# Two routed-expert layers: routing computed together with the shared expert, router logits made in the norm, and the last layer's results stored at token rows

### What does this kernel compute?

```python
# layer 0: 64 experts, top 2, and a shared expert
scores = h @ gate_w.T                                   # (1250, 64)
top, which = top_k(scores, 2)
share = 2.5 * sigmoid(top) / sum(sigmoid(top))          # 0 beyond an expert's 1024 places
routed = sum over q of share[q] * (silu(h @ w1[e]) * (h @ w3[e])) @ w2[e],  e = which[q]
x = x + routed + (silu(h @ sw1) * (h @ sw3)) @ sw2

# layer 1: 16 experts, top 1, each with int(1.2 * 1250 / 16) = 93 places
p = softmax(h @ switch_w.T + switch_b)
e, share = argmax(p), max(p)
y = (h @ expert_w[e].T + expert_b[e]) if the token has a place, else h
out = x + y * share
```

### What does the change do?

Routing, shared hidden layer and shared output become one block: TensorE works through the 20 hidden jobs, VectorE puts pieces of the routing between its first ten jobs, and the token list is read during the output tiles. Intermediate routing tiles use the space of the normed rows, so VectorE first waits until those are stored. The first three gathers of token rows for the experts are issued in this block. Both routers' logits are matmuls inside the norms, one tile behind the transposes, with gate weights loaded earlier; the norms no longer wait for their stores. In the last layer the norm stores its rows twice, the second copy into the result tensor, GpSimd scatters each expert's results over it at the tokens' rows through four buffers (two before), and the combine reads that tensor in order and has no copy under a mask. The first eight expert weights of the last layer are all loaded in the block of the linear layer instead of from the block before. The output weights of `stage_irreps_out` are loaded during the edge stage, and its bias is added tile by tile. Cut to its core, outer indentation removed:

```diff
-if xn_dram is not None:
-    for t in range(0, TILES, 2):
+for t in range(0, TILES, 2):
+    for dram in copies:
         sp.wait_ge(normed, t + 2)
         for part in PARTS:
-            sp.dma_start(tiles_of(xn_dram)[part, t:t + 2, :], xn[part, t:t + 2, :]).then_inc(saved, 16)
-    sp.wait_ge(saved, 32 * (TILES // 2))
+            sp.dma_start(tiles_of(dram)[part, t:t + 2, :], xn[part, t:t + 2, :]).then_inc(stored, 16)
...
+    if logits is not None and t >= 1:
+        if t == 1:
+            pe.wait_ge(logits.gate.loaded, 16)
+        pe.wait_ge(kept, t)
+        logits.add(pe, xT, t - 1)
+if logits is not None:
+    pe.wait_ge(kept, TILES)
+    logits.add(pe, xT, TILES - 1).then_inc(logits.scored, 1)
...
+def add(self, pe, xT, t):
+    col = (t % self.per) * self.experts
+    for c in range(KD):
+        last = pe.matmul(self.out[0:P, t // self.per, col:col + self.experts], xT[:, c, t * P:(t + 1) * P],
+                         self.gate.tensors[0][:, c, :], start=(c == 0), stop=(c == KD - 1))
+    return last
...
+w_next.load(sp, (w["L0_gnn_W_o0"], w["L0_gnn_W_o1"], row(w["L0_gnn_b_o0"], P)))
...
     sp.dma_start(x[part, :, :], tiles_of(x_dram)[part, :, :]).then_inc(loaded, 16)
-sp.dma_start(o0[:, :], w["L0_gnn_W_o0"]).then_inc(loaded, 16)
-sp.dma_start(o1[:, :], w["L0_gnn_W_o1"]).then_inc(loaded, 16)
-sp.dma_start(b_o0[:, :], row(w["L0_gnn_b_o0"], P)).then_inc(loaded, 16)
...
 def _(dve):
-    dve.wait_ge(loaded, 80)
+    dve.wait_ge(loaded, 32)
+    dve.wait_ge(weights.loaded, 48)
     for t in range(TILES):
         dve.wait_ge(filled, t + 1)
         dve.tensor_tensor(x[:, t, 0:MUL], x[:, t, 0:MUL], outp[0:P, t % 2, 0:MUL], ALU.add)
         v = x[:, t, MUL:D].rearrange("p (u m) -> p m u", m=3)
         dve.tensor_tensor(v, v, outp[0:P, t % 2, MUL:D].rearrange("p (m u) -> p m u", m=3),
                           ALU.add).then_inc(added, 1)
-    dve.wait_ge(added, TILES)
-    for t in range(TILES):
+        dve.wait_ge(added, t + 1)
         dve.tensor_tensor(x[:, t, 0:MUL], x[:, t, 0:MUL], b_o0[:, :], ALU.add).then_inc(biased, 1)
     dve.wait_ge(biased, TILES)
...
+def stage_route_and_shared(nc, k, w, xT, x, room, routing, hidden_w, out_w, stored, ring, slots, weights, weight_rows, token_rows,
+                           tokens_dram, fetched):
...
             ap=slots[:, t, q:q + 1], axis=0), in_=token[:, t, q:q + 1], in_offset=None).then_inc(scattered, 16)
-pool.wait_ge(scattered, 16 * 2 * TILES)
+pool.wait_ge(filled, len(jobs))
+pool.memset(fetched.rows[:, :, :], 0.0).then_inc(zeroed, 1)
+pool.wait_ge(zeroed, 2)
+pool.wait_ge(listed_rows, 1)
+pool.wait_ge(stored, 32 * (TILES // 2))
+for n in range(3):
+    fetched.fetch(pool, n)
...
+def job(n):
+    q, c = jobs[n]
+    if n >= 2:
+        pe.wait_ge(used, n - 1)
+    for h, wt in enumerate((w1, w3)):
+        for r in range(KD):
+            last = pe.matmul(pair[:, n % 2, h * CH:(h + 1) * CH], wt[:, r, q * 128:(q + 1) * 128],
+                             xT[:, r, c * CH:(c + 1) * CH], start=(r == 0), stop=(r == KD - 1))
+    last.then_inc(filled, 1)
+pe.wait_ge(hidden_w.loaded, 32)
+for n in range(4):
+    job(n)
 pe.wait_ge(counted, 1)
...
               start=False, stop=True)
 pe.matmul(tot[:, 0:EXPERTS], k.ones[0:P, :], before[:, TILES, :], start=True, stop=True).then_inc(ranked, 1)
-pe.wait_ge(listed_in, 16)
-pe.transpose(tot[:, 128:128 + STEPS], listed[:, :], k.ident[0:STEPS, 0:STEPS]).then_inc(turned, 1)
+for n in range(4, len(jobs)):
+    job(n)
+pe.wait_ge(out_w.loaded, 16)
+pe.wait_ge(used, len(jobs))
+for t in range(TILES):
+    if t >= 2:
+        pe.wait_ge(added, t - 1)
+    for c in range(KD):
+        last = pe.matmul(lg[0:P, t % 2, :], hT[:, c, t * P:(t + 1) * P], w2[:, c, :],
+                         start=(c == 0), stop=(c == KD - 1))
+    last.then_inc(out_filled, 1)
+    if t == LISTED_AT:
+        pe.wait_ge(listed_in, 16)
+        pe.transpose(tot[:, 128:128 + STEPS], listed[:, :], k.ident[0:STEPS, 0:STEPS]).then_inc(turned, 1)
...
-act.wait_ge(exp_asked, 1)
-act.activation(sig[:, :, :], best[:, :, 0:2], ACT.Exp, scale=-1.0).then_inc(exped, 1)
+act.preload_act_table_set(EXP_LN)
+for n in range(len(jobs)):
+    act.wait_ge(filled, n + 1)
+    if n >= 2:
+        act.wait_ge(used, n - 1)
+    act.activation(e[:, n % 2, :], pair[:, n % 2, 0:CH], ACT.Exp, scale=-1.0).then_inc(exped, 1)
+    if n == 0:
+        act.wait_ge(exp_asked, 1)
+        act.activation(sig[:, :, :], best[:, :, 0:2], ACT.Exp, scale=-1.0).then_inc(sig_exped, 1)
...
+def job(n):
+    q, c = jobs[n]
+    dve.wait_ge(exped, n + 1)
+    g, out = e[:, n % 2, :], hT[:, q, c * CH:(c + 1) * CH]
+    link(dve.tensor_scalar(g, g, 1.0, None, ALU.add))
+    link(dve.reciprocal(g, g))
+    link(dve.tensor_tensor(out, pair[:, n % 2, 0:CH], g, ALU.mult))
+    dve.tensor_tensor(out, pair[:, n % 2, CH:2 * CH], out, ALU.mult).then_inc(used, 1)
+def choose():
+    dve.wait_ge(scored, 1)
+    dve.wait_ge(stored, 32 * (TILES // 2))
+    for h in range(2):
...
+choose()
+job(0)
+mark()
+job(1)
+counts()
+job(2)
+scores()
+job(3)
+bases()
+job(4)
+places()
+job(5)
+slots_of(0)
+slots_of(1)
+place_all()
+job(6)
+job(7)
+weigh()
+job(8)
+compare_tiles()
+job(9)
+overflow_rows()
+for n in range(10, len(jobs)):
+    job(n)
+for t in range(TILES):
+    dve.wait_ge(out_filled, t + 1)
+    dve.tensor_tensor(x[:, t, :], x[:, t, :], lg[0:P, t % 2, :], ALU.add).then_inc(added, 1)
+    if t == LISTED_AT + 2:
+        dve.wait_ge(turned, 1)
+        link(dve.tensor_copy(token_rows[:, 0, :], tot[:, 128:128 + STEPS]))
+        dve.tensor_single_scalar(token_rows[:, 1, :], token_rows[:, 0, :], 1,
+                                 ALU.logical_shift_right).then_inc(listed_rows, 1)
...
-pool.memset(xg[:, :, :], 0.0).then_inc(emptied, 1)
-pool.wait_ge(emptied, 1)
-for n in range(3):
-    fetch(n)
...
 @block.tensor
 def _(pe):
-    pe.wait_ge(loaded, 32)
-    for t in range(TILES):
-        for c in range(KD):
-            last = pe.matmul(lg[0:P, t * SWITCH:(t + 1) * SWITCH], xT[:, c, t * P:(t + 1) * P], gate[:, c, :],
...
 link(dve.tensor_scalar(keep[:, :], pos[:, :], float(SCAP), None, ALU.is_lt))
-link(dve.tensor_scalar(near[:, :], pos[:, :], float(SCAP - 1), None, ALU.min))
-link(dve.scalar_tensor_tensor(place[:, 0, :], best_f[:, :], 128.0, near[:, :], ALU.mult, ALU.add))
-link(dve.tensor_copy(gather_slots[:, :], place[:, 0, :]))
...
+def fetch(e):
     if e >= 4:
         pool.wait_ge(turned, e - 3)
     pool.indirect_dma_start(out=xg[:, e % 4, :], out_offset=None, in_=xn_dram,
-                            in_offset=bass.IndirectOffsetOnAxis(ap=token_rows[:, e:e + 1], axis=0)
-                            ).then_inc(x_in[e % 4], 16)
+                            in_offset=bass.IndirectOffsetOnAxis(ap=token_rows[:, e:e + 1], axis=0),
+                            bounds_check=N - 1, oob_is_err=False).then_inc(x_in[e % 4], 16)
+def store(e):
+    pool.wait_ge(y_set, e + 1)
+    pool.indirect_dma_start(out=y_dram, out_offset=bass.IndirectOffsetOnAxis(
+        ap=token_rows[:, e:e + 1], axis=0), in_=y[:, e % 4, :], in_offset=None,
+        bounds_check=N - 1, oob_is_err=False).then_inc(y_out[e % 4], 16)
+pool.wait_ge(stored, 64 * (TILES // 2))
+for e in range(3):
+    fetch(e)
+for e in range(SWITCH):
+    if e + 3 < SWITCH:
+        fetch(e + 3)
+    store(e)
...
+if e >= 4:
+    dve.wait_ge(y_out[e % 4], 16 * (e // 4))
+dve.tensor_tensor(y[:, e % 4, :], outp[:, e % 2, :], bias[:, e % 4, :], ALU.add).then_inc(y_set, 1)
...
-@block.gpsimd
-def _(pool):
-    for t in range(TILES):
-        pool.indirect_dma_start(out=got[:, t, :], out_offset=None, in_=y_dram,
-                                in_offset=bass.IndirectOffsetOnAxis(ap=gather_slots[:, t:t + 1], axis=0)
-                                ).then_inc(fetched[t], 16)
 @block.vector
 def _(dve):
-    dve.tensor_copy(kept[:, :], keep[:, :]).then_inc(chain, 1)
-    dve.wait_ge(chain, 1)
-    for t in range(TILES):
-        dve.wait_ge(fetched[t], 16)
-        dve.copy_predicated(xn[:, t, :], kept[:, t:t + 1].to_broadcast([P, D]), got[:, t, :]).then_inc(chain, 1)
-        dve.wait_ge(chain, t + 2)
-        dve.scalar_tensor_tensor(x[:, t, :], xn[:, t, :], share[:, t:t + 1], x[:, t, :],
+    for t in range(TILES):
+        if t % 2 == 0:
+            dve.wait_ge(fetched[t // 2], 32)
+        dve.scalar_tensor_tensor(x[:, t, :], got[:, t, :], share[:, t:t + 1], x[:, t, :],
                                  ALU.mult, ALU.add).then_inc(final, 1)
...
+for t in range(0, TILES, 2):
+    for part in PARTS:
+        sp.dma_start(got[part, t:t + 2, :], tiles_of(y_dram)[part, t:t + 2, :]).then_inc(fetched[t // 2], 16)
...
+with ExitStack() as sharing:
+    s5 = Shop(nc, sharing, "sharing")
+    w_gate = Ahead(s5, "gate", ([128, KD, EXPERTS],))
+    w_hidden, w_out = Ahead(s5, "hidden", (square, square)), Ahead(s5, "out", (square,))
+    routing = Logits(s5, w_gate, 2, EXPERTS)
```

(174 more changed lines are left out.)

188 lines of the change are left out of this document (73 added, 115 removed).

### What does the profiler show before the change?

How to read it: one execution, slowest core, us unless ns; L and a number is a source line. 1 busy time by engine, 2 the same in 40 slices (tenths; PEclk the granted TensorE clock), 3 DMA queues, 4 the chain that set the end, 5 groups by cost and what they waited for, 6 DMA issues and landing times. The chain is left out here.

```text
span 3338.1 us, 41732 instructions
## 1 busy us (share of the span) xinstructions
PE 2730.6 (82%) x12633; PEld 1454.5 (44%) x12633; DVE 1890.4 (57%) x3068; ACT 1430.7 (43%) x3457; POOL 1632.4 (49%) x1493
## 2 busy tenths in 40 slices
PE   1489996199999999999999842979994999899746
PEld 0343332144444444444444442733331448778433
DVE  6522233288888888888888824624445410655412
ACT  0112220177787877777777710013331102255210
POOL 3768888567776777677677403046771000000022
PEclk9689998599999999999999965989997999999958
DMA  4341112477777777777777550078895100000246
GB/s 156 92 109 32 32 23 53 144 234 235 247 239 247 239 246 240 242 244 245 242 246 243 156 162 18 0 278 318 326 323 162 57 2 1 3 0 0 101 126 220
DMA packets 198195, 524.25 MB, mean 157 GB/s; under 512 B 53971, under 2 KB 72158, under 8 KB 198099
## 3 DMA queue, kind: packets, MB, share of 16 engines
q0 software_dynamic: 119104, 344.84, 32.9%
q1 hardware_dynamic: 76691, 173.99, 15.1%
q10 hardware_dynamic: 2304, 4.20, 0.3%
HBM read 545.02 MB, written 51.04 MB: 179 GB/s over the span
## 5 line engine op out<-in xcount | busy, mean ns | idle before, releaser
L689 POOL DMA_INDIRECT edge_at_d<-table_d,edge_ids x360 | 493.9, 1372 | 166.6 <-issue 92.4
L697 POOL DMA_INDIRECT edge_at_s<-table_s,edge_ids x360 | 369.5, 1026 | 188.6 <-issue 107.8
L555 POOL DMA_INDIRECT records<-records_rec,records_plc x330 | 404.6, 1226 | 104.4 <-issue 101.4
L868 ACT ACTIVATE edge_scaled<-edge_at_s,edge_rec 128x256 f32<-128x256 f32 x1080 | 449.4, 501 | 0.0
L780 PE MATMUL edge_sums<-edge_msg,edge_spread 128*125 128x512 f32 x720 | 384.2, 616 | 15.5 <-DVE edge_msg L994 6.2
L2354 POOL MEMSET switch_none<- 16x128 f32 x1 | 0.2, 194 | 642.9 <-POOLq L141 642.9
L781 PE MATMUL edge_sums<-edge_scaled,edge_spread 128*125 128x384 f32 x720 | 291.6, 487 | 0.0
L717 PE MATMUL edge_turn<-k_ident,edge_at_s 128*128 128x128 f32 x1080 | 140.5, 281 | 118.3 <-DVE edge_at_s L939 117.1
L962 DVE TENSOR_TENSOR edge_ww<-edge_wb,edge_wa_sb 128x1024 f32<-128x1024 f32 x180 | 219.8, 1221 | 23.8 <-ACT edge_wa_sb L855 16.6
L939 DVE TENSOR_TENSOR edge_at_s<-edge_at_s,edge_at_d 128x1536 f32<-128x1536 f32 x90 | 158.4, 1760 | 95.9 <-DMA edge_at_s<-table_s,edge_ids 95.8
L781 PEld LDWEIGHTS edge_sums<-edge_scaled,edge_spread 128*125 128x125 f32 x720 | 135.5, 188 | 174.3 <-issue 174.3
(11 more groups left out here) (396 smaller groups left out, 5491.6 us busy)
## 6 DMA issues: line engine op xcount, KB each, us to landing
experts_mat<-in_L_ffn_w_dram SPq DMA_DIRECT2D x54, 1024.0 KB, 8.0
ffn_mat<-in_L_ffn_w_dram SPq DMA_DIRECT2D x42, 1024.0 KB, 6.5
sw_switch<-in_L_ffn_expert_w_dram SPq DMA_DIRECT2D x16, 1024.0 KB, 10.3
records<-records_pad POOLq DMA_DIRECT2D x10, 720.0 KB, 16.5
edge_rec<-records SPq DMA_DIRECT2D x90, 80.0 KB, 2.1
records_rec<-in_edges_dram POOLq DMA_DIRECT2D x10, 644.5 KB
edge_at_d<-table_d,edge_ids POOLq DMA_INDIRECT x360
edge_at_s<-table_s,edge_ids POOLq DMA_INDIRECT x360
```

The costliest lines, as they stand in the source:

```text
L555: pool.indirect_dma_start(out=self.records, out_offset=bass.IndirectOffsetOnAxis(ap=self.plc[:, b, f:f + 1], axis=0), in_=self.rec[:, b, f ...
L689: pool.indirect_dma_start(out=at_d[:, rd, j, :], out_offset=None, in_=table_d, in_offset=bass.IndirectOffsetOnAxis(ap=ids[:, rr, j, 0:1], ...
L697: pool.indirect_dma_start(out=at_s[:, rs, j, :], out_offset=None, in_=table_s, in_offset=bass.IndirectOffsetOnAxis(ap=ids[:, rr, j, 1:2], ...
L868: done = act.activation(scaled[:, c % 2, j, m, :, :], units[:, 1 + m:5:3 - m, :], ACT.Copy, scale=rec[:, c % RINGR, j, 33 + m:34 + m])
```

### How fast was the old version?

| what | value |
|---|---|
| profiled execution: time / span | 3339.83 us / 3338.1 us |
| busy share of the span: PE, DVE, ACT, POOL | 82%, 57%, 43%, 49% |
| 1926 to 1961 us, `stage_irreps_out`: longest wait of PE, for its last weights | 14.39 us |
| 1961 to 1989 us, first norm and its store: PE busy, granted clock, moved | 7.38 us, 0.62, 205 GB/s |
| 1989 to 2008 us, routing logits: PE busy, granted clock | 16.99 us, 0.50 |
| 2008 to 2074 us, routing: PE, DVE, POOL busy, clock | 5.37, 31.28, 25.67 us, 0.53 |
| 2074 to 2152 us, shared hidden layer: PE, DVE busy, clock | 73.54, 56.91 us, 0.96 |
| 2152 to 2191 us, shared output: PE busy, clock | 35.35 us, 0.97 |
| 2191 to 2600 us, routed experts: PE busy, clock | 347.63 us, 0.92 |
| 3185 to 3206 us, last logits: PE busy, clock | 16.98 us, 0.51 |
| 3206 to 3237 us, last routing: DVE, POOL busy | 8.75, 12.17 us |
| 3310 to 3338 us, last combine: DVE, POOL busy, moved | 14.71, 13.01 us, 184 GB/s |

### What did the forecast say?

No engine was taken to be at its limit where the change acts: one stage waits for the next. Terms of 20 + 46 + 4 + 10 + 6 = 86 us gave 3257 us, between 3235 and 3285.

### What happened to the run time?

New time over old: 0.978, so faster.

The changed kernel takes 3269.6 us (median of 4, 3265.93 to 3273.99); the kernel before took 3342.8 us beside it (median of 4, 3341.42 to 3346.66). The ratio is 0.978, 95% interval 0.9763 to 0.9797: 73.2 us less. The profiled executions have spans of 3338.1 and 3270.2 us.

A forecast was written before the change was run, and what follows sets the result against it.

The forecast's parts named there:

- Routing merged with the hidden layer: Layer 0's routing and 20 hidden jobs: ten at VectorE's pace, 62 us, ten at TensorE's, 35; 97 for 143, 46 gained.
- Logits in the norm with earlier output weights: Layer 0's logits between the norm's transposes, some 4 us from output weights: routing starts near 1988, not 2008.1; 20 us gained.
- The routed experts' start: After the shared output: the wait for the gathers' start (2191 against 2188 us) goes, with the landing; about 4 us gained.
- Last layer: Last layer: about 10 us gained at the logits, 6 in the combine's tail; the rows' second store hides behind routing.
- The rival: Merged block: TensorE stays at 0.5 clock, jobs 140 us, output 74; no gain, 3345 us; within 0.2% 0.02, slower 0.03.

### Why was the prediction near in time and wrong in parts?

The kernel went from 3342.8 to 3269.6 us, where 3257 was predicted, in a range of 3235 to 3285. The main cause of the gain, the largest part that a run shows alone, is that GpSimd's 20 scatters of the token list, and the reading back, no longer stand between routing and shared expert. The scatters take about 1.18 us each with 0.30 us between them. With only these moved beside the hidden layer, in the kernel before, it took 3316.2 us beside 3344.75 (ratio 0.9912, interval 0.9894 to 0.9929): 28.6 of the 73.2 us.

- **Routing merged with the hidden layer, 143 to 97 us, 46 gained.** Measured 142.8 to 102.5, 40.3 gained. The hidden layer is 20 jobs. The first ten with the routing, paced by VectorE, were put at 62 us and took 63.4; the other ten, paced by TensorE, were put at 35 and took 39. There VectorE waits 4.28 us at the thirteenth job. TensorE, which had idled for a third of the stretch before (19.84 of 30 us busy), did the next 10 us at a granted clock of 0.71 and needed 10.00 us for two jobs that take 7.02 elsewhere in the block. So the size was nearly right. How much of it needs the interleaving the prediction didn't say, and the runs say little: with the list alone moved the stretch lasted 114.0 us (28.7 less), with one block but all routing ahead of the jobs 109.0, and with the pieces between jobs 102.5. By difference 5.0 us are the second block's start with two jobs done ahead, and 6.5 the pieces. In the times, the kernel with all routing ahead of the jobs took 3276.3 us, ratio 0.9787 (0.9766 to 0.9809), which can't be told from the changed kernel.
- **Logits in the norm with earlier output weights, 20 us gained.** This step failed. The traces give 11.7: 14.05 from the norm's first operation to the logits and 4.88 from the output weights (put at some 4), less 7.23 of new wait in front of the norm. The prediction took TensorE's 14.1 us of wait for the gate weights as time that goes. But SyncE's queue had 8.1 us of it on the reset of spent semaphores and only 2.6 on the norm's store, and the load's issue to TensorE's start was another 2.3. The reset moved ahead of the norm, where VectorE now waits 7.77 us in place of 0.54. And matmuls between the transposes save nothing: with the logits put behind the norm again the kernel took 3266.4 us, ratio 0.9759 (0.9735 to 0.9783), and the stretch lasted 33.1 us in place of 33.3.
- **The routed experts' start, 4 us gained.** 9.2 in the traces. The prediction took the 3 us from the end of the output to the first gather's issue, and about 1 us for the landing of its rows. The landing was put too small: before, TensorE started 6.9 us after that issue (2191.00 to 2197.90). The gather, now issued at 2133.98, lands while the shared output ends (last addition near 2140), and TensorE's wait of 10.55 us fell to 2.48. No run had this alone.
- **Last layer, 10 us at the logits and 6 at the end.** 7.5 and 5.1: at the logits TensorE's 7.38 us of wait went, and the matmuls in turn saved hardly anything there either (24.7 us in place of 25.2). Then 3.6 were lost between, which the prediction put at nothing: with the results stored to tokens' rows, each store waits for VectorE and stands on GpSimd ahead of the next gather. TensorE then waits 1.09 and 1.44 us for rows that it had in time before. So the last layer gives 9.0 and not 16. This too is read from the traces alone.
- **The rival, TensorE at half clock through the merged block (3345 us).** It did not come: the granted clock was 0.95 from 2000 to 2036 us and 0.93 from 2036 to 2066, though VectorE's pieces held TensorE back. What came of it is the slow stretch from 2066 to 2076 us, at 0.71, and VectorE's wait of 4.28 us there.

In sum: 11.7 + 40.3 + 9.2 + 9.0 = 70.2 us in the four terms, for 86 predicted; the rest of the span gave 2.2 back, and 68.0 are left in the spans. Logits, merged block and last layer were put 8.3, 5.7 and 7.0 us too high, the routed experts' start 5.2 too low. Of the 73.2 us by the times, runs show 28.6 (the list); that the interleaving gives no more than some us, and the logits' place nothing, they show as well. How the other 45 us or so divide is read from the stages of the two traces.

### What carries over to other kernels?

Before work is woven together piece by piece, move the longest serial chain that uses an idle engine (here 20 small scatters and a read-back) beside work that doesn't need it: that alone was two fifths of the gain, with none of the interleaving. Read what a wait is made of in the queue that performs it: a wait "for a load" held 8 us of semaphore reset, which no earlier load removes. When stores and gathers share an in-order queue, a store that waits for its data delays the gathers behind it, so a gain at the end can cost some of it in the loop.

### What did the runs show of the hardware?

TensorE's granted clock in the changed kernel, by stretch (busy us and count of PE, PEld, DVE, ACT, POOL, then the clock, the DMA share and GB/s):

```profile
1974.00:1999.00 25.00, 24.76 (x120) 24.28 (x120) 4.21 (x10) 5.90 (x10) 0.00 (x0) 0.50 0.42 145
...
2036.00:2066.00 30.00, 19.84 (x81) 16.22 (x82) 28.87 (x41) 1.89 (x5) 20.29 (x15) 0.93 0.06 2
2066.00:2076.00 10.00, 9.85 (x33) 8.00 (x33) 5.43 (x7) 0.56 (x2) 5.88 (x5) 0.71 0.08 4
```

In the norm TensorE is busy for 24.76 of 25 us by the records, with small transposes and 64-column logits, and the clock stays at 0.50, its lower level of 1.2 GHz, throughout. The Trainium skill, "TensorE: Matmul & The Clock Gate", Part 1, says that the clock is set by how busy the engine has been recently; here 25 us of records with hardly a gap didn't raise it, so in these rows being busy by the records did not go with the full clock. With the logits put behind the transposes the means were 0.71 (1973 to 1982 us) and 0.57 (1983 to 1998), and the work took as long. In the merged block the mean was 0.93 while TensorE was busy for two thirds of the time (2036 to 2066), with one slow job in it, 5.33 us at 2036.76 behind a wait of 2.28. In the ten us after it the mean was 0.71.

GpSimd's small indirect scatters run one after another at 1.18 us and 0.30 us of issue, with one longer one among the 20 (3.60 us in the changed kernel, 3.33 before), whether the other engines wait for them, as before, or work beside them. The Trainium skill, "DMA: Bandwidth & Descriptors", section Issuing engine by pattern, puts indirect transfers on GpSimd; the traces agree, all of them being in its queue.

The reset of about a hundred semaphores (104 in the changed kernel's norm, 119 in the routing before) keeps SyncE's queue waiting for 7.2 and 8.1 us, and the stage behind it with it.
